# Identity matmuls in planned waits of TensorE, and new part lengths in the planner of a two-lane decoder kernel

**Trace summary.** How to read it: one execution, slowest core, us unless ns; L and a number is a source line. 1 busy time by engine, 2 the same in 40 slices (tenths; PEclk the granted TensorE clock), 3 DMA queues, 4 the chain that set the end, 5 groups by cost and what they waited for, 6 DMA issues and landing times.

```text
span 1059.6 us, 17169 instructions
## 1 busy us (share of the span) xinstructions
PE 883.7 (83%) x6266; PEld 585.3 (55%) x6266; DVE 721.5 (68%) x1704; ACT 605.2 (57%) x1228; POOL 436.6 (41%) x457
## 2 busy tenths in 40 slices
PE   1759887999889768788996888899888987878987
PEld 0524454656668633566773345465666763256866
DVE  3756876787865468786547488778887546878622
ACT  1435885976666361556433388688666747145632
POOL 4333655456533106534122265655654321553400
PEclk9868998989999889999856899999999998889966
DMA  6410000000000000000000000000000000000000
GB/s 112 108 29 1 1 2 1 2 1 1 2 2 1 1 0 0 1 2 2 6 15 0 1 1 2 2 1 2 1 1 1 2 1 1 0 1 1 2 1 20
DMA packets 33646, 8.69 MB, mean 8 GB/s; under 512 B 23555, under 2 KB 33180, under 8 KB 33564
## 3 DMA queue, kind: packets, MB, share of 16 engines
q1 hardware_dynamic: 27840, 7.23, 3.2%
q10 hardware_dynamic: 5723, 0.37, 0.3%
HBM read 6.55 MB, written 1.05 MB: 7 GB/s over the span
## 4 chain that ended last, share of the span: by engine, by line
PE 54%; DVE 21%; ACT 14%; issue 6%; POOL 3%; DMA 1%; SPq 1%; DVEq 0%; ACTq 0%
PE psum L837 7%; PE psum L825 7%; PE psum L699 6%; PE psum L707 5%; PE psum L856 5%; ACT room_p L1163 5%; PE psum L863 4%; PE psum L684 3%; PE psum L880 3%; PE psum L997 3%; DVE scratch L1552 2%; DVE nmax L1409 2%; DVE wide_k L1506 2%; PE psum L989 2%; DVE stat L1536 2%
## 5 line engine op out<-in xcount | busy, mean ns | idle before, releaser
L1797 POOL TENSOR_TENSOR room_p<-room_p,rrec 128x1024 f32<-128x1024 f32 (+3 forms) x128 | 159.1, 1253 | 141.5 <-DVE rrec L1413 140.6
L1163 ACT ACTIVATE room_p<-psum,nmax 128x512 f32<-128x512 f32 x256 | 172.6, 695 | 25.6 <-DVE nmax L1409 25.4
L1409 DVE TENSOR_REDUCE nmax<-psum 128x2 f32<-128x1024 f32 x128 | 154.0, 1210 | 21.4 <-PE psum L699 21.2
L1834 POOL TENSOR_TENSOR rstd<-var_eps,minus_half 128x2 f32<-128x2 f32 x96 | 67.3, 701 | 214.1 <-DVE var_eps L1547 198.2
L699 PE MATMUL psum<-wide_k,wide_q 32*128 32x512 f32 x512 | 115.0, 656 | 24.5 <-ACT room_p L1163 19.9
L1852 POOL TENSOR_TENSOR scratch<-scratch,sm 128x616 f32<-128x616 f32 x64 | 77.0, 1215 | 108.2 <-DVE sm L1588 108.2
L707 PEld LDWEIGHTS psum<-ident,room_p 128*128 128x128 f32 x640 | 73.0, 146 | 51.7 <-issue 25.9
L707 PE MATMUL psum<-ident,room_p 128*128 128x128 f32 x640 | 88.8, 287 | 5.7 <-POOL room_p L1797 5.5
L856 PE MATMUL psum<-wide_k,wide_q 128*128 128x308 f32 x256 | 79.1, 438 | 6.9 <-ACT wide_q L1268 3.5
L1288 ACT ACTIVATE wide_v<-psum 77x1024 f32<-77x1024 f32 x64 | 63.6, 1016 | 30.0 <-PE psum L863 29.7
L699 PEld LDWEIGHTS psum<-wide_k,wide_q 32*128 32x128 f32 x512 | 36.4, 187 | 67.5 <-ACT room_p L1163 44.2
(11 more groups left out here) (263 smaller groups left out, 1798.8 us busy)
## 6 DMA issues: line engine op xcount, KB each, us to landing
x_in<-in_x_dram SPq DMA_DIRECT2D x8, 128.0 KB, 2.3
li_a<-in_L_xattn_a_li_w_dram SPq DMA_DIRECT2D x4, 256.0 KB, 4.3
out_dram<-x SPq DMA_DIRECT2D x8, 128.0 KB, 1.9
wq_a<-in_L_xattn_a_wq_dram SPq DMA_DIRECT2D x2, 256.0 KB, 4.1
wo_a<-in_L_xattn_a_li_w_dram SPq DMA_DIRECT2D x2, 256.0 KB, 4.0
wide_o<-in_L_ffn_w_dram SPq DMA_DIRECT2D x2, 256.0 KB, 4.1
moe_w<-in_L_ffn_w_dram SPq DMA_DIRECT2D x2, 256.0 KB
wk_a<-in_L_xattn_a_wk_dram SPq DMA_DIRECT2D x1, 256.0 KB, 5.9
```

The lines of the kernel that those rows point to most:

```text
L1163: ins = A(p_ring[:, n % P_RING, g, :], ps[:, k, :], ACT.Exp, bias=nmax[b][:, n % 2, g:g + 1], accum_out=rsum[b][:, n % 2, g:g + 1])
L1409: V.tensor_reduce(nmax[b][:, n % 2, 2 * p:2 * p + 2], ps, AX_X, ALU.max, negate=True).then_inc(*by("row_max", n, p))
L1797: G.tensor_tensor(part_p, part_p, last(rrec[b][:, n % 2, 2 * p:2 * p + 2], T - (n % NT) * P), ALU.mult).then_inc(*by("p_scaled", n, p))
L1834: return G.tensor_tensor(dst, src, minus_half[0:src.shape[0], :].to_broadcast([src.shape[0], n]), ALU.pow).then_inc(*by(*tell))
```

**Timings so far.**

| what | value |
|---|---|
| time, median of 2 runs | 1065.78 us (1065.47 to 1066.08) |
| time of the profiled execution | 1061.36 us |
| span of the profiled execution | 1059.6 us |
| mean granted TensorE clock over the span | 0.909 of full speed |
| PE busy | 883.7 us (83%), 6266 matmuls |
| DVE busy | 721.5 us (68%) |
| ACT busy | 605.2 us (57%) |
| POOL busy | 436.6 us (41%) |
| chain that ended last | PE 54%, DVE 21%, ACT 14%, issue 6%, POOL 3% |

**Reference program.**

```python
def reference(x, ctx_512, ...):                     # x 4x512x128, context 4x77x64, all f32
    x = x + _L0_attn_ref(_layernorm(x), ...)        # shift, gate, norm, a 64-state scan over the tokens, projection
    x = x + _L0_xattn_ref(_layernorm(x), ctx_512, ...)   # two attentions of 16 heads x 32: causal self, then cross; each with an MLP
    x = x + _L0_ffn_ref(_layernorm(x), ...)         # hidden 512, float8-like rounding
    x = x + _L1_attn_ref(_layernorm(x), ...)        # gated linear attention, 16 heads x 8
    x = x + _L1_xattn_ref(_layernorm(x), ctx_512, ctx_512, ...)  # cross attention, 16 heads x 8
    x = x + _L1_ffn_ref(_layernorm(x), ...)         # 8 experts x 64, top 2
    return x

def _mha(x, y, ...):                                # of _L0_xattn_ref
    xn, yn = _ln(x, lnx_g, lnx_b), _ln(y, lny_g, lny_b)
    q, k, v = einsum(xn, wq), einsum(yn, wk), einsum(yn, wv)
    a = softmax(einsum('bhsd,bhtd->bhst', q, k) * D ** (-0.5))
    a = a * mask                                    # causal one only: zero where t <= s
    x_out = x + einsum('bhst,bhtd->bhsd', a, v) @ li1_w + li1_b
    return x_out + gelu(_ln(x_out, ln3_g, ln3_b) @ li2_w + li2_b) @ li3_w + li3_b

def _L1_ffn_ref(x, ...):
    logits = einsum('bsd,ed->bse', x_norm, c_norm) + einsum('bsd,ed->bse', x, w_route)
    gates = _top_k_softmax(logits, 2)
    h = gelu(einsum('bsd,edh->bseh', x, w1) + b1)
    return einsum('bse,bsed->bsd', gates, einsum('bseh,ehd->bsed', h, w2) + b2)
```

**Patch.** Four things change together. (1) Assumed lengths in `batch_parts` are set anew, so that order, banks and gaps of the plan are computed from other numbers. (2) `schedule` also notes, for each TensorE part that opens a bank, the planned gap before it, and `fillers` turns gaps into counts. (3) `room` issues that many 128x128 identity products, up to four in one instruction of up to 512 columns, into the bank that it has just seen free; the real product overwrites them. (4) In all parts the wait for the bank now comes first, then the fillers, then the wait for the inputs.

```diff
-        return chain(h, (tag, h), after, ("dve", 0.62), ("pe", 0.25, ("one", "T", ln, h)), ("act", us))
+        return chain(h, (tag, h), after, ("dve", 0.65), ("pe", 0.3, ("one", "T", ln, h)), ("act", us))
...
-        at = part(h, ("in_stats", h), "pool", 1.03, (("in_stats", h), "dve"))
+        at = part(h, ("in_stats", h), "pool", 0.72, (("in_stats", h), "dve"))
...
-        at = chain(h, ("ln1_norm", h), at, ("dve", 2.2), ("pool", 1.03))
+        at = chain(h, ("ln1_norm", h), at, ("dve", 2.7), ("pool", 0.72))
...
-    at = chain("m", "gla_rms", at, ("pe", 0.9, ("one", "GM")), ("act", 3.9), ("dve", 1.5))
+    at = chain("m", "gla_rms", at, ("pe", 0.9, ("one", "GM")), ("act", 3.9), ("dve", 2.8))
...
+ARRAY = {"shift": 0.85, "mix_kv": 0.45, "mixed": 0.45, "ctx_norm": 0.3, "moe_route": 0.15, "moe_gates_fm": 0.4, "moe_mix": 0.06, "s": 0.85, "t": 0.75, "v": 0.6}
+FILL_US = 0.215
+FILL_SPAN = 3.4
+FILL_WANTED = 2.6
...
+def fillers(busy, idle):
+
+    work, filled = list(busy), {}
+    for part, gap, start in idle:
+        recent = sum(w for s, f, w in work if start - FILL_SPAN < f <= start)
+        n = int(min(gap * 0.85, max(FILL_WANTED - recent, 0.0) + max(gap - 2.0, 0.0) * 0.6) / FILL_US)
+        if n > 0:
+            filled[part] = n
+            work.append((start - n * FILL_US, start, n * FILL_US))
+    return filled
...
+        if opens:
+            idle.append(((b, it) + (tag,), start - max(opened + 0.1, busy[-1][1] if busy else 0.0), start))
+        if e == "pe":
+            busy.append((start, start + us, us * ARRAY.get(kind_of(tag), 0.95)))
...
-                def room(*key):
+                def room(*key, part=None):
+
                     name, _, before = SLOTS[(b, it) + key]
                     for other, n in before:
                         pe.wait_ge(sem("free_" + other), n)
-                    return slot(name), (sem("full_" + name), 1)
+                    ps = slot(name)
+                    n = FILLERS.get((b, it, part), 0)
+                    while n > 0:
+                        k = min(n, 4)
+                        out = ps[:, 0:k * P] if name.startswith("one") else ps[:, 0, 0:k * P]
+                        mm(out.rearrange("p (k t) -> p k t", k=k), ident[:, :], bc(ident[:, :], k), start=True, stop=True)
+                        n -= k
+                    return ps, (sem("full_" + name), 1)
...
-                def turn(ln):
-
+                def turn(ln, tag):
+
+                    ps, full = room("T", ln, h, part=(tag, h))
                     pe.wait_ge(*at("normed", ln, h))
-                    ps, full = room("T", ln, h)
```

More of the change, by code:

```diff
@@ L89, in front @@
         part(h, ("shift", h), "pe", 0.5, (("in_norm", 1 - h), "act"), opens=[(("one", "shift", h), (("shift", h), "dve"))])
-        part(h, ("shift", h), "dve", 1.25, (("shift", h), "pe"), (("ungated", h), "pool"))
-        at = part(h, ("shift", h), "pool", 1.03, (("shift", h), "dve"))
-        part(h, ("mix_norm", h), "dve", 0.62, at)
+        part(h, ("shift", h), "dve", 1.45, (("shift", h), "pe"), (("ungated", h), "pool"))
+        at = part(h, ("shift", h), "pool", 0.72, (("shift", h), "dve"))
+        part(h, ("mix_norm", h), "dve", 0.65, at)
         part(h, ("mix_norm", h), "pe", 0.25, (("mix_norm", h), "dve"), opens=[(("one", "T", LN_SHIFT, h), (("mix_norm", h), "act"))])
-        at = part(h, ("mix_norm", h), "act", 0.48, (("mix_norm", h), "pe"), (("shift", 1 - h), "pe"))
+        at = part(h, ("mix_norm", h), "act", 0.57, (("mix_norm", h), "pe"), (("shift", 1 - h), "pe"))
         part(h, ("mix_kv", h), "pe", 0.9, at, opens=[(("one", "kv", h), (("mix_scan", h), "dve"))])
-        part(h, ("mix_kv", h), "act", 0.85, (("mix_kv", h), "pe"))
+        part(h, ("mix_kv", h), "act", 1.2, (("mix_kv", h), "pe"))
         part(h, ("mix_scan", h), "dve", 1.2, (("mix_kv", h), "act"), *([(("mix_scan", 0), "dve")] if h else []))
-        at = chain(h, ("mixed", h), (("mix_scan", h), "dve"), ("pe", 0.5, ("one", "mixed", h)), ("dve", 1.3), ("pool", 1.03))
-        at = chain(h, ("ln1_norm", h), at, ("dve", 2.2), ("pool", 1.03))
-        at = normed(h, "a1_norm", LN_A1, at, 0.95)
+        at = chain(h, ("mixed", h), (("mix_scan", h), "dve"), ("pe", 0.5, ("one", "mixed", h)), ("dve", 1.45), ("pool", 0.72))
+        at = chain(h, ("ln1_norm", h), at, ("dve", 2.7), ("pool", 0.72))
+        at = normed(h, "a1_norm", LN_A1, at, 1.03)
         part(h, ("y_a1", h), "pool", 0.7, (("a1_norm", h), "dve"))
@@ L104, in attention_out @@
     def attention_out(t, h, at, mlp):
-        at = chain(h, (t + "_out", h), at, ("pe", 1.8, ("one", "out_" + t, h)), ("dve", 1.25), ("pool", 1.03))
+        at = chain(h, (t + "_out", h), at, ("pe", 1.8, ("one", "out_" + t, h)), ("dve", 1.45), ("pool", 0.72))
         if not mlp:
             return at
-        at = normed(h, t + "_h_norm", LN_A1H if t == "a1" else LN_A2H, at, 0.48)
+        at = normed(h, t + "_h_norm", LN_A1H if t == "a1" else LN_A2H, at, 0.57)
         part(h, (t + "_y", h), "pool", 0.7, ((t + "_h_norm", h), "dve"))
         at = quarters(h, t + "_hid", at, "act", 0.85, "hid_" + t)
-        at = chain(h, (t + "_mlp", h), at, ("pe", 1.8, ("one", "mlp_" + t, h)), ("dve", 1.25), ("pool", 1.03))
+        at = chain(h, (t + "_mlp", h), at, ("pe", 1.8, ("one", "mlp_" + t, h)), ("dve", 1.45), ("pool", 0.72))
         return at
@@ L134, in middle @@
         at = attention_out("a1", h, (("a1", "o", A1_STEPS - 1), "dve"), True)
-        at = chain(h, ("ln2_norm", h), at, ("dve", 2.2), ("pool", 1.03))
-        at = normed(h, "a2_norm", LN_A2, at, 0.48)
+        at = chain(h, ("ln2_norm", h), at, ("dve", 2.7), ("pool", 0.72))
+        at = normed(h, "a2_norm", LN_A2, at, 0.57)
         part(h, ("y_a2", h), "pool", 0.7, (("a2_norm", h), "dve"))
@@ L143, in middle @@
         at = quarters(h, "ffn_hid", at, "act", 0.85, "hid_ffn")
-        at = chain(h, ("ffn", h), at, ("pe", 0.6, ("one", "ffn", h)), ("dve", 1.7), ("pool", 1.03))
+        at = chain(h, ("ffn", h), at, ("pe", 0.6, ("one", "ffn", h)), ("dve", 1.9), ("pool", 0.72))
         normed(h, "gla_norm", LN_GLA, at, 0.4)
     def rear(h):
-        at = chain(h, ("gla_out", h), ("gla_rms", "dve"), ("pe", 0.5, ("one", "gla_out", h)), ("dve", 1.25), ("pool", 1.03))
+        at = chain(h, ("gla_out", h), ("gla_rms", "dve"), ("pe", 0.5, ("one", "gla_out", h)), ("dve", 1.45), ("pool", 0.72))
         at = normed(h, "xa_norm", LN_XA, at, 0.4)
@@ L169, in rear @@
             end = part(h, ("moe_mix", h, j), "dve", 0.65, (("moe_mix", h, j), "pe"), (("moe_hid", h, j), "act"))
-        chain(h, ("moe_out", h), end, ("pe", 2.5, ("one", "moe", h)), ("dve", 0.4))
+        chain(h, ("moe_out", h), end, ("pe", 2.5, ("one", "moe", h)), ("dve", 0.42))
     for h in both:
@@ L290, in take, with kind_of @@
             self.last[k:k + wide] = [(name, self.count[name])] * wide
+ARRAY = {"shift": 0.85, "mix_kv": 0.45, "mixed": 0.45, "ctx_norm": 0.3, "moe_route": 0.15, "moe_gates_fm": 0.4, "moe_mix": 0.06, "s": 0.85, "t": 0.75, "v": 0.6}
+FILL_US = 0.215
+FILL_SPAN = 3.4
+FILL_WANTED = 2.6
+def kind_of(tag):
+    if isinstance(tag, tuple):
+        return tag[1] if isinstance(tag[1], str) else tag[0]
+    return tag
+def fillers(busy, idle):
[7 more added lines that the diff above has]
+    return filled
 def schedule(offset):
@@ L306, in schedule @@
     banks, done, order, inside = Banks(), {}, [], None
+    busy, idle = [], []
     while True:
@@ L337, in schedule @@
     assert all(at[key] == len(todo[key]) for key in todo), [(key, todo[key][at[key]]) for key in todo if at[key] < len(todo[key])]
-    return order, banks.uses, done
-ORDER, SLOTS, TIMES = schedule(LANE_OFFSET)
+    return order, banks.uses, done, fillers(busy, idle)
+ORDER, SLOTS, TIMES, FILLERS = schedule(LANE_OFFSET)
 A1_ORDER = [(b, it) for b, it, stream, tag, e in ORDER if tag == ("a1", "gate")]
@@ L667, in whole @@
                 for t, n in (("xa", 0), ("a2", 1)):
+                    ps, full = room("CK", t, part="ck_" + t)
                     need("w_ctx")
@@ L670, in whole @@
                     pe.wait_ge(*emptied("T", LN_IN, 1))
-                    ps, full = room("CK", t)
                     for m_ in range(NM):
@@ L675, in whole @@
                     yield "ck_" + t
-                need("w_a1")
-                for h in both:
-                    pe.wait_ge(*emptied("T", LN_A1, h))
                 for key, fm in (("q", fm1), ("k", fm2)):
                     for j in range(2):
-                        ps, full = room(key + "_a1", j)
+                        ps, full = room(key + "_a1", j, part=("a1_" + key, j))
+                        if key == "q" and j == 0:
+                            need("w_a1")
+                            for h in both:
+                                pe.wait_ge(*emptied("T", LN_A1, h))
                         for n in range(2):
@@ L687, in whole @@
                 for j in range(2):
-                    ps, full = room("v_a1", j)
```

(103 more changed lines are left out.)

30 lines of the change are left out of this document (9 added, 21 removed).

**After the run.** The edit cost 2.2% of the run time.

| what | before | after |
|---|---|---|
| time, median | 1066.38 us (10 runs) | 1092.18 us (11 runs) |
| ratio to before | | 1.0222 (95% interval 1.0179 to 1.0264) |
| profiled execution, time / span | 1061.36 / 1059.6 us | 1097.05 / 1095.3 us |
| mean granted TensorE clock | 0.909 | 0.918 |
| PE busy / rest of the span | 883.7 / 175.9 us | 951.0 / 144.3 us |

The account below looks back on a forecast made before the run. TensorE was taken to bound the kernel, busy 883.7 of 1059.6 us. 1066 - 25 (clock) + 5 (late fillers), order at nothing, gave 1046, leaned to 1042 us; range 1012 to 1068 in 8 of 10.

Parts of the forecast that it names:

- the new order was put at nothing, 8 us either way: Whole kernel: new order and banks, from lengths that moved by a few tenths, cost nothing in the middle, 8 us either way.
- 25 us from the clock: Low-clock stretches of TensorE: fillers recover half of the 43 to 56 us, taken as 25 us.
- the 43 to 56 us of a perfect filling: Whole span: low clock costs about 80 us of TensorE busy time; at 54 to 70% on the chain, the most returned.
- The fall that I had called plain: TensorE busy 1.25 of 4 us, then clock falls to 0.59 and stays at 0.50 although busy; fillers reach such falls.
- the lean from 1046 to 1042 us: Layer norm waits, 35.4 us in 19 stretches, sit on both lanes' way into low-clock stretches, so slightly below the 1046 sum.
- 5 us for fillers in waits that aren't there: Waits the plan shows and the chip lacks: late groups of four, at most about 0.74 us each, push the chain; 5 us.
- Falls that fillers can't reach: At 540 to 560 us TensorE has no gap yet is granted 0.59, so no wait can be filled.
- the sort of product: Reason for 0.59 at 540 to 560 us, beside 1.00 in an equally full stretch at 320 us: the sort of product counts.
- The way to the other side: Real waits shorter than planned: some 60 groups delay products 0.5 us each, clock falls anyway; 1086 us, slower by over 2%: 0.08.

**Why the prediction was wrong.**

The forecast was 1042 us, and the kernel took 1092 us, 2.2% above before, outside the range of 1012 to 1068 us, and slower where a faster one was forecast.

**The failing step: the new order was put at nothing, 8 us either way.** The part lengths were taken as numbers that moved by a few tenths, though the diff has one that went from 1.5 to 2.8 us, with all the thought going to the fillers. With the new lengths alone and no filler, the kernel took 1092.8 us, 1.0229 of before (1.0168 to 1.0290): 0.0229 x 1066 = 24 us, which is the whole measured loss (1.0222 with everything). This is the main cause: the longer VectorE lengths made the planner choose another order (with other banks), which is slower on the chip. With the VectorE lengths of before put back, all other new lengths kept and no filler, the kernel took 0.9984 of before; with the new VectorE lengths alone, 1.0262. In the trace without fillers TensorE does nothing for 22.6 us more than before and is busy for 7.3 us more, for the same 6266 matmul records. No single wait carries it: TensorE's waits for layer norms rose from 35.4 to 44.6 us, but they are 44.6 us as well in the kernel that took 0.9984 of before.

**The new lengths are not worse.** Adding a result and taking its statistics ran on VectorE from 1014.73 to 1016.16 us in the trace before, 1.43 us from start to end; the plan had 1.25 and now has 1.45. The part of the largest change, the last VectorE part of the linear attention, is two instructions with means of 1.64 and 1.16 us there, 2.80 us together; the plan had 1.5 and now has 2.8. The other lengths were not compared. Truer lengths gave a worse order. The planner takes at each step the part that can start first and never looks back, so nothing ties a truer input to a better result. Its own plan hinted at it before any run: it ended at 992.2 us instead of 958.1 us, and with the old order and banks kept under the new lengths it would have ended at 977.7 us. It is a hint and no measure: with all new lengths but the one line of the MLP outputs, put back to 1.25 us on VectorE and 1.03 us on GpSimd, the plan ended at 976.2 us, and the kernel took 1.0232 of before. Which changes of the order cost the time, and whether the order or the banks carry it, stays open; that was not tried.

**25 us from the clock, as half of the 43 to 56 us of a perfect filling.** The mechanism was right and the size was not. Fillers alone on the order of before made the kernel 0.9906 of before (0.9874 to 0.9938), 10 us faster, where the sum had 25 - 5 = 20 us. In its trace the granted clock rose from 0.909 to 0.933 and real products took 26.0 us less TensorE time. The 25 us were meant as time off the end, after scaling by TensorE's share of the chain; about as much came back in busy time alone.

The fall that I had called plain, behind an idle wait at 1008 to 1012 us, was not reached at all. With fillers alone its place got none, and the wait of 2.16 us and the fall behind it stayed: start, length, piece, idle time before it; then the window.

```profile
1009.08 3.75 PE L881 MATMUL psum<-wo_xa,wide_o 128*128 128x128 f32 x16 [2.16 <-ACT wide_o L1333]
```

```profile
1008.00:1012.00 4.00, 2.92 (x14) 2.95 (x15) 0.00 (x0) 2.39 (x8) 0.00 (x0) 0.54 0.00 0
```

Fillers stand where the plan has a gap, and ahead of this kind of product (the output projections of the last cross attention in the second pass) it has 0.76 us at most. The norm waits, on which the lean from 1046 to 1042 us rested, did shrink, to 12.0 us with fillers alone.

**5 us for fillers in waits that aren't there.** It was too low. In the kernel with fillers alone 69.6 us of identity products replaced only 45.6 us of idle time, so 24.0 us came on top of TensorE's work, against 26.0 us of cheaper products in the same pair of traces. With fillers in the new order it was 22.9 us (77.1 - 54.2) against 17.1 us. The prediction priced a late group of four at 0.74 us, but one place can hold several groups: the longest row of fillers, at 597.75 us in the changed kernel, ran 5.85 us. One place shows a filler that is longer than its wait, in the chain from the scan to the norm of the first pass. The changed kernel: start, length, piece.

```profile
43.58 3.06 PE L696 MATMUL psum<-ident 128*128 128x512 f32 x8
46.57 1.16 PE L881 MATMUL psum<-WoT,scratch 64*128 64x128 f32 x8
```

And the same order without fillers, with the idle time before it:

```profile
46.02 0.68 PE L882 MATMUL psum<-WoT,scratch 64*128 64x128 f32 x4 [2.12 <-DVE scratch L1665]
```

A real wait of 2.12 us got 3.06 us of fillers, since the plan saw one of 3.3 us, and the product behind it started 0.55 us later. The front didn't make this up: it ended at 78.3 us with fillers and at 78.1 us without. On the order of before the fillers brought its end from 75.8 to 73.7 us.

**Falls that fillers can't reach.** This held as far as it says that a full TensorE can be at the low clock: in the changed kernel it was full from 560 to 580 us, with real products of 64 and 128 rows and no filler, and was granted 0.50. The reason given, the sort of product, is only in part shown. With the fillers cut to 8 rows the changed kernel took 1.067 of before, and TensorE was granted 0.56 and 0.50 while busy for 39.23 of 40 us, so there the rows of the product made the difference. Why products of 64 and 128 rows were at 0.50 from 560 to 580 us stays open.

The Trainium skill ("TensorE: Matmul & The Clock Gate", section "What's actually happening") says that the throttled state is the default and that activity releases it. If activity is time busy, the traces do not agree: TensorE was busy for 20.00 of 20 us in both cases and was granted 0.50 and 0.56. The two levels that the Trainium skill gives there, 1.2 and 2.4 GHz, are those of the traces: the same eight products took 2.00 and 1.09 us.

**The way to the other side.** The prediction named late fillers as the way to a slower kernel, at 1086 us, and gave 0.08 to it. The kernel came out at 1092 us, but with the fillers left out it was as slow, so that the two times lie near each other is luck. In the new order late fillers cost what the clock gave back; in the old order they cost less than that, by 10 us.

**What to carry to other kernels.**

When a change touches the inputs of a planner, its new order is a change of its own, to be priced and run alone, however small the numbers look. Here it cost 2.3%, while the fillers alone, on the old order, gained 0.9%, and truer lengths were no protection. Look at the end of the plan first, with the old order kept and with the new one: here 977.7 against 992.2 us. That is a warning only, as one slow order had a good plan. A filler pays only while it replaces idle time. Sum it as filler time, less the idle time that it replaced, less what the real products became cheaper; here, on the old order, that was +69.6 - 45.6 - 26.0 = -2.0 us of span between two traces. And see that the filler stands at the wait that the trace shows, not only at one that the plan shows.

**What the runs showed of the hardware.**

- Identity products of 8 rows didn't keep TensorE at 2.4 GHz. Busy for 20.00 of 20 us from 60 to 80 us, it was granted 0.56. With products of 128 rows in the same places of the program the same window had 0.91.
- A full TensorE can be at the low clock on products of 64 and 128 rows too: 20.00 of 20 us busy, granted 0.50, from 560 to 580 us of the changed kernel.
- With the fillers of 8 rows the first key projection started at 105.5 us instead of 78.3 us. The fillers as a group took 111.0 us instead of 77.1 us.
- The record of the granted clock starts at its first change, at 55.8 us with fillers of 8 rows. Windows before that read 1.00 while products took 1.99 us that took 1.11 us at 2.4 GHz. Ahead of the first change a product's length is the witness, and not the clock column.
